# First attention of a four-layer kernel: V placed by direct DMAs, weight rounding on ScalarE, mantissas later in VectorE's step

**Profile.** How to read it: one execution, slowest core, us unless ns; L and a number is a source line. 1 busy time by engine, 2 the same in 40 slices (tenths; PEclk the granted TensorE clock), 3 DMA queues, 4 the chain that set the end, 5 groups by cost and what they waited for, 6 DMA issues and landing times. The chain is left out here.

```text
span 2043.6 us, 61795 instructions
## 1 busy us (share of the span) xinstructions
PE 1860.1 (91%) x27105; PEld 1509.4 (74%) x27105; DVE 1202.8 (59%) x1703; ACT 1083.1 (53%) x1889; POOL 724.8 (35%) x982
## 2 busy tenths in 40 slices
PE   5899869999999999997799986899999999999986
PEld 3666558887887887876678865788778878888765
DVE  7787532432323333242455435888888888888783
ACT  4566433444434444342455533677677767777661
POOL 5777600000010000010333321456555565655441
PEclk9999979999999999998799997999999999999997
DMA  6222000000000000001201004322332142223110
GB/s 189 85 74 66 32 21 1 21 21 1 21 1 21 21 1 22 1 21 39 80 27 34 18 24 128 89 65 65 85 106 60 58 118 86 65 68 114 52 48 24
DMA packets 148839, 106.03 MB, mean 52 GB/s; under 512 B 22259, under 2 KB 144984, under 8 KB 148568
## 3 DMA queue, kind: packets, MB, share of 16 engines
q1 hardware_dynamic: 148568, 102.00, 16.7%
HBM read 76.33 MB, written 25.65 MB: 50 GB/s over the span
## 5 line engine op out<-in xcount | busy, mean ns | idle before, releaser
L2203 ACT ACTIVATE E_prob<-E_ps_s,E_negmax 128x1024 f32<-128x1024 f32 x256 | 284.7, 1115 | 143.2 <-DVE E_negmax L2517 142.8
L2517 DVE TENSOR_REDUCE E_negmax<-E_ps_s 128x1 f32<-128x1024 f32 x256 | 301.5, 1219 | 87.9 <-PE E_ps_s L2022 87.7
L2524 DVE STREAM_TRANSPOSE E_prob<-E_prob 128x1024 f32<-128x1024 f32 x256 | 304.0, 1226 | 23.7 <-ACT E_prob L2203 11.4
L2041 PEld LDWEIGHTS E_ps_o<-E_prob,E_vrep 32*64 32x64 f32 x15872 | 231.9, 130 | 69.1 <-ACT E_part L2229 56.3
L2041 PE MATMUL E_ps_o<-E_prob,E_vrep 32*64 32x128 f32 x15872 | 263.7, 274 | 16.6 <-issue 7.3
L1625 ACT ACTIVATE F_raw<-F_ps,ffn_scales 128x512 f32<-128x512 f32 x128 | 88.2, 689 | 288.2 <-PE F_ps L1535 288.2
L1535 PE MATMUL F_ps<-F_ha,ffn_w_rounded 128*128 128x512 f32 x1024 | 240.5, 395 | 0.0
L1535 PE MATMUL F_ps<-F_hb,ffn_w_rounded 128*128 128x512 f32 x1024 | 240.2, 395 | 0.0
L1535 PEld LDWEIGHTS F_ps<-F_hb,ffn_w_rounded 128*128 128x128 f32 x1024 | 192.3, 188 | 46.7
L1535 PEld LDWEIGHTS F_ps<-F_ha,ffn_w_rounded 128*128 128x128 f32 x1024 | 191.2, 188 | 48.0 <-issue 1.6
L2419 POOL TENSOR_TENSOR E_part<-E_part 128x512 f32<-128x512 f32 x93 | 119.3, 1283 | 253.4 <-ACT E_part L2229 253.4
(11 more groups left out here) (293 smaller groups left out, 3942.2 us busy)
## 6 DMA issues: line engine op xcount, KB each, us to landing
E_vrep<-E_v_all SPq DMA_DIRECT2D x128, 256.0 KB, 3.0
A_w_stage<-in_L_ffn_h_wT SPq DMA_DIRECT2D x16, 512.0 KB, 4.6
E_v_all<-E_vst SPq DMA_DIRECT2D x32, 256.0 KB, 2.2
F_x<-x SPq DMA_DIRECT2D x9, 512.0 KB, 3.7
A_x<-in_x SPq DMA_DIRECT2D x16, 256.0 KB, 4.2
x<-A_x SPq DMA_DIRECT2D x16, 256.0 KB, 2.2
x<-F_x SPq DMA_DIRECT2D x8, 512.0 KB, 2.9
C_x<-x SPq DMA_DIRECT2D x16, 256.0 KB, 5.5
```

The costliest lines, as they stand in the source:

```text
L2041: mm = pe.matmul(low[64 * j:64 * j + 64, g, :], vrep[rows, slot, KB // 4 * (quarter % 2) + k, dh * j:dh * (j + 1)], prob[rows, u % 2, :, j ...
L2203: act.activation(prob[:, s // UT % 2, s % UT, j, :], ps_s[:, j, :], ACT.Exp, bias=negmax[:, at:at + 1], scale=1.0, accum_out=den[:, 2 * c ...
L2517: dve.tensor_reduce(negmax[:, at:at + 1], ps_s[:, j, :], AX.X, ALU.max, negate=True).then_inc(d_max, 1)
L2524: dve.transpose(at, at).then_inc(d_t, 1)
```

**Timings so far.**

| what | value |
|---|---|
| time, median of 3 runs | 2040.79 us (2038.08 to 2045.28) |
| profiled execution: time / span | 2045.28 us / 2043.6 us |
| busy in the span: PE, DVE, ACT, POOL | 1860.1, 1202.8, 1083.1, 724.8 us |
| first attention, 66 to 196 us: PE, DVE, ACT, POOL busy | 119.34, 108.16, 79.99, 104.29 of 130 us |
| first attention, 196 to 240 us: PE, DVE, ACT, POOL busy | 41.01, 33.46, 24.29, 34.35 of 44 us |
| granted PE clock, 0 to 25 / 25 to 75 / 75 to 100 us | 1.00 / 0.86 / 1.00 |
| a 512 KB load into `w_stage` (16 of them), issue to landing | 4.6 us, median |
| GpSimd's rounding of a chunk, 128 x 1024, 22 of them | 26.3 us in all, 1194 ns each |
| ScalarE's busiest operation here, exp of 128 x 1232 | 1230 ns each |

**Task.**

```python
x = x + tanh(g_xattn[0]) * xattn0(layernorm(x), ctx, ctx)      # 16 heads of 16, 77 context rows: the change is here
x = x + tanh(g_ffn[0])   * ffn0(layernorm(x))                  # ternary weights w1, w2, h1, h2, w3
x = x + tanh(g_xattn[1]) * xattn1(layernorm(x), ctx)
x = x + tanh(g_ffn[1])   * ffn1(layernorm(x))

def xattn0(q, k, v):
    qh, kh, vh = heads(q @ wq.T + bq), heads(k @ wk.T + bk), heads(v @ wv.T + bv)
    attn = softmax(einsum('bhqd,bhkd->bhqk', qh * SCALE, kh))
    return merge(einsum('bhqk,bhkd->bhqd', attn, vh)) @ wo.T + bo
```

**Change tried.** V is written from `v_sb` straight into `v_blk` by small DMAs, one for each head and 128-row piece (`v_pieces`); the DRAM scratch, `v_k`, the mask and the multiplies on GpSimd are gone. `v_blk` and all of `prob_all` are zeroed by VectorE at the start, after the biases and before the first statistics, and the first placing waits for that. ScalarE instead of GpSimd rounds the weight chunks, at the end of its step. VectorE's mantissa work moves behind the statistics, V and the residual in its step. The load of chunk 5 (`STAGE + 1`) moves behind the placing of the first batch's V and four loads of x. The early one-element Exp on ScalarE is gone.

```diff
--- before.py
+++ after.py
@@ -118,15 +118,7 @@
     SEG = HR * S2
     parts_of = {(g, c): range((g * C + c) * SEG // P, ((g * C + c + 1) * SEG - 1) // P + 1)
                 for g in range(RG) for c in range(C)}
-    tiles = sorted((k - ks[0], g * C + c, k) for (g, c), ks in parts_of.items() for k in ks)
-    tile_of = {(m // C, m % C, k): i for i, (_, m, k) in enumerate(tiles)}
-    runs = []
-    for i, (_, _, k) in enumerate(tiles):
-        if runs and k == tiles[i - 1][2] + 1:
-            runs[-1][2] += 1
-        else:
-            runs.append([i, k, 1])
-    v_rows = nc.dram_tensor(f"{tag}_v_rows", [2, KC * P, dh], F32, kind="Internal").ap()
+    tile_of = {at: i for i, at in enumerate((g, c, k) for (g, c), ks in parts_of.items() for k in ks)}
     CHUNKS = len(ffn.src)
     CHUNK_AT = {T: i for i, T in enumerate(CHUNK_STEPS)}
     gate = gates[:, 0, 0:1]
@@ -153,10 +145,7 @@
         obias = sb("obias", [P, D])
         kt = sb("kt", [P, 2, C, HR, S])
         v_sb = sb("v", [S, HD])
-        v_blk = sb("v_blk", [P, 2, len(tiles), HR, dh])
-        v_mask = sb("v_mask", [P, len(tiles), HR])
-        v_k = sb("v_k", [P, KC, dh])
-        warm = sb("warm", [P, 1])
+        v_blk = sb("v_blk", [P, 2, len(tile_of), RT])
         x = sb("x", [P, XR, 2, D])
         stats = sb("stats", [P, 2 * PB, 6])
         mv = sb("mv", [P, 2, 2 * PB, 2])
@@ -186,6 +175,19 @@
         ps_o = ctx.enter_context(nc.psum_tensor(f"{tag}_ps_o", [P, C, PAIR], F32))
         ps_m = ctx.enter_context(nc.psum_tensor(f"{tag}_ps_m", [P, 512], F32))
 
+        def v_pieces():
+
+            for g in range(RG):
+                for c in range(C):
+                    for j in range(HR):
+                        at = (g * C + c) * SEG + j * S2
+                        end = at + S
+                        while at < end:
+                            k, row = divmod(at, P)
+                            n = min(end - at, P - row)
+                            yield g, c, j, k, row, n, S - (end - at)
+                            at += n
+
         def v_step(b):
 
             return 2 * PB * b - 3 if b else -1
@@ -201,8 +203,7 @@
             "mask_made", "qbias_made", "kbias_made", "obias_made", "pad_zeroed"))
         stat, root_done, ln = sem("stat"), sem("root"), sem("ln")
         root_pair = sem("root_pair")
-        s_zeroed, v_stored, v_in, v_placed, s_warm = (sem(n) for n in ("v_zeroed", "v_stored", "v_in", "v_placed", "warm"))
-        s_no_v = sem("no_v")
+        s_vblk = [sem("v_placed0"), sem("v_placed1")]
         e_x, e_q, e_k, e_v, e_y = (sem(f"pe_{n}") for n in ("x", "q", "k", "v", "y"))
         e_s, e_t, e_pv, e_r = (sem(f"pe_{n}") for n in ("s", "t", "pv", "r"))
         x_taken, q_made, k_made, v_made = (sem(n) for n in ("x_taken", "q_made", "k_made", "v_made"))
@@ -212,7 +213,7 @@
         own_v, own_p = sem("own_v"), sem("own_p")
         s_gates_in, s_gates, s_ident = sem("gates_in"), sem("gates_made"), sem("ident_made")
         s_chunk = [sem(f"chunk_in{i}") for i in range(STAGE)]
-        s_scales, p_rounded, d_bits, d_worst, e_worst, d_inexact = (sem(n) for n in (
+        s_scales, a_rounded, d_bits, d_worst, e_worst, d_inexact = (sem(n) for n in (
             "scales_in", "chunk_rounded", "bits", "worst", "worst_t", "inexact_made"))
 
         STEPS = range(-12, TILES + 3)
@@ -233,7 +234,7 @@
             def load_chunk(i):
                 src = ffn.src[i]
                 if i >= STAGE:
-                    sp.wait_ge(p_rounded, i - STAGE + 1)
+                    sp.wait_ge(a_rounded, i - STAGE + 1)
                     sp.wait_ge(d_bits, i - STAGE + 1)
                 sp.dma_start(w_stage[:, i % STAGE, :].rearrange("p (k n) -> p k n", n=src.shape[2]),
                              src).then_inc(s_chunk[i % STAGE], 16)
@@ -248,18 +249,13 @@
 
             def place_v(b):
 
-                if b == 0:
-                    sp.wait_ge(s_zeroed, 32)
                 sp.wait_ge(v_made, b + 1)
-                to = v_rows[b % 2, 0:H * S2, :].rearrange("(g c j s) e -> s c g j e", g=RG, c=C, j=HR)
-                of = v_sb[:, :].rearrange("s (c g j e) -> s c g j e", c=C, g=RG, j=HR)
-                for c in range(C):
-                    for j in range(HR):
-                        sp.dma_start(to[0:S, c, :, j, :], of[:, c, :, j, :]).then_inc(v_stored, 16)
-                sp.wait_ge(v_stored, 16 * C * HR * (b + 1))
-                if b:
-                    sp.wait_ge(v_placed, b)
-                sp.dma_start(v_k[:, :, :], v_rows[b % 2].rearrange("(k p) e -> p k e", p=P)).then_inc(v_in, 16)
+                if b >= 2:
+                    sp.wait_ge(e_pv, PB * (b - 1))
+                for g, c, j, k, row, n, s0 in v_pieces():
+                    at = (HC * c + HR * g + j) * dh
+                    sp.dma_start(v_blk[row:row + n, b % 2, tile_of[g, c, k], dh * j:dh * (j + 1)],
+                                 v_sb[s0:s0 + n, at:at + dh]).then_inc(s_vblk[b % 2], 16)
 
             bq, bk, bv, bo = bias
             load_x(0)
@@ -282,15 +278,12 @@
                 load_x(n)
             load_w(3, wo, woT)
             load_ctx(1)
-            sp.wait_ge(s_no_v, 1)
-            for b in range(2):
-                sp.dma_start(v_rows[b].rearrange("(k p) e -> p k e", p=P), v_k[:, :, :]).then_inc(s_zeroed, 16)
             load_chunk(STAGE)
-            load_chunk(STAGE + 1)
+            sp.wait_ge(s_pad, 1)
             place_v(0)
             for n in range(2 * PB, XR):
                 load_x(n)
-            at = STAGE + 2
+            at = STAGE + 1
             for n in range(NP):
                 if n % PB == 1 and n // PB + 2 < B:
                     b = n // PB + 2
@@ -411,13 +404,13 @@
                     if n:
                         pe.wait_ge(o_out, n)
                     if n % PB == 0:
-                        pe.wait_ge(v_placed, b + 1)
+                        pe.wait_ge(s_vblk[b % 2], 16 * len(list(v_pieces())) * (b // 2 + 1))
                 longest = max(len(ks) for ks in parts_of.values())
                 for i in range(longest):
                     for g in range(RG):
                         ks = parts_of[g, part]
                         if i < len(ks):
-                            mm = pe.matmul(ps_o[RT * g:RT * (g + 1), part, :], v_blk[:, b % 2, tile_of[g, part, ks[i]], :, :].rearrange("p j e -> p (j e)"),
+                            mm = pe.matmul(ps_o[RT * g:RT * (g + 1), part, :], v_blk[:, b % 2, tile_of[g, part, ks[i]], :],
                                            pt[:, n % 2, ks[i], :], start=i == 0, stop=i == len(ks) - 1)
                 if part:
                     mm.then_inc(e_pv, 1)
@@ -531,8 +524,10 @@
                     act.wait_ge(o_out, n)
                 act.activation(rt[:, :, :], ps_m[:, :].rearrange("p (c w) -> p c w", c=C), ACT.Copy).then_inc(r_taken, 1)
 
-            act.wait_ge(s_warm, 1)
-            act.activation(warm[:, :], warm[:, :], ACT.Exp)
+            def round_chunk(i):
+                act.wait_ge(s_chunk[i % STAGE], 16 * (i // STAGE + 1))
+                act.activation(ffn.w[:, i * WCH:(i + 1) * WCH], w_stage[:, i % STAGE, :], ACT.Copy).then_inc(a_rounded, 1)
+
             act.wait_ge(s_qbias, 1)
             act.wait_ge(s_kbias, 1)
             k_evacuate(0)
@@ -557,6 +552,8 @@
                     k_evacuate((T + 5) // 8)
                 if not odd and 0 <= n + 3 < NP:
                     layer_norm(n + 3)
+                if T in CHUNK_AT:
+                    round_chunk(CHUNK_AT[T])
 
         @block.gpsimd
         def _(pool):
@@ -601,20 +598,6 @@
                 pool.tensor_tensor(x[:, n % XR, :, :], x[:, n % XR, :, :], spread(obias[:, :].unsqueeze(1), 1, 2),
                                    ALU.add).then_inc(r_biased, 1)
 
-            def round_chunk(i):
-                pool.wait_ge(s_chunk[i % STAGE], 16 * (i // STAGE + 1))
-                pool.tensor_copy(ffn.w[:, i * WCH:(i + 1) * WCH], w_stage[:, i % STAGE, :]).then_inc(p_rounded, 1)
-
-            def block_v(b):
-                pool.wait_ge(v_in, 16 * (b + 1))
-                if b >= 2:
-                    pool.wait_ge(e_pv, PB * (b - 1))
-                for i, k, n in runs:
-                    ins = pool.tensor_tensor(v_blk[:, b % 2, i:i + n, :, :], spread(v_k[:, k:k + n, :].unsqueeze(2), 2, HR),
-                                             spread(v_mask[:, i:i + n, :].unsqueeze(3), 3, dh), ALU.mult)
-                ins.then_inc(v_placed, 1)
-
-            pool.memset(warm[:, :], 0.0).then_inc(s_warm, 1)
             own.step(pool.memset(ident[:, :], 0.0))
             pool.affine_select(out=ident[:, :], in_=ident[:, :], compare_op=ALU.not_equal, fill=1.0,
                                base=0, pattern=[[-1, P]], channel_multiplier=1).then_inc(s_ident, 1)
@@ -623,16 +606,6 @@
                                         base=0, pattern=[[-dh, HC]], channel_multiplier=1))
```

(31 more changed lines are left out.)

**Outcome.** The kernel now needs 0.62% more time.

| | before | changed |
|---|---|---|
| time, median of 4 runs | 2040.55 us (2038.08 to 2045.28) | 2053.53 us (2051.61 to 2057.12) |
| ratio | | 1.0062, 95% interval 1.004 to 1.0086 |
| profiled execution: time / span | 2045.28 / 2043.6 us | 2047.01 / 2045.3 us |
| last residual of the first attention starts | 252.28 us | 263.56 us |
| VectorE, last layer, first to last instruction | 1241.85 to 2039.84 us | 1247.94 to 2041.59 us |

What follows compares the result with a forecast made beforehand. In the first attention VectorE, ScalarE and the DMA queue limit the start, TensorE each step from the third tile on. Late scores after chunk 5 (+7 us) and later returns (-3) sum to +4 us: 2045 us, range 2036 to 2054.

Steps and rivals of the forecast that it cites:

- the issue time of the 25 pieces: Placing one batch's V in the first attention: 25 transfers take 10.6 us, priced from four issues in 1.70 us.
- when the placing starts: V of the first batch, stored from 37.1 before, is issued from about 41 to 51.5 and lands near 54.
- The steps behind these: Chunk 5, issued near 54.5, lands near 59.5; the scores behind the first V product start near 65: +7 us.
- The start: Before the first scores: memsets add about 4.5 us, casts leaving GpSimd return about 2.5, ScalarE's rounding 1.1; scores 3 to 4 later.
- The return in the steady part: Later in the first attention: shorter mantissa steps (some 3 us), earlier roots and idle ScalarE, less late mantissas; together about -3 us.
- a charge for late mantissas: In three even steps of the first attention the mantissas follow the residual and cost part of 1.2 us each.
- earlier roots: Later in the first attention, with GpSimd relieved of casts and V blocks, roots arrive earlier; no size given.
- The way to the other side: ScalarE and VectorE catch up after chunk 5; GpSimd's relief removes most of TensorE's 11 us of gaps: about 2033 us.

**Why the range held and the sum did not.**

The forecast was 2045 us, 4 us over the kernel before, in a range of 2036 to 2054. The measured 2053.53 us lies 0.5 us inside its upper edge, 13.0 us over the kernel before, and as the 13.0 is uncertain by some 5 us, it is luck that the time lies inside. The direction and the place of the loss were right; the size was too small by a factor of three. Below, the lag of a step is how much later it starts than in the kernel before, each kernel by its one trace; it is taken at VectorE's row maxima of a tile's scores, one instruction in each of the 32 tiles.

**The main cause, shown.** One batch's V goes into `v_blk` by 25 small DMAs, whose issue takes 19.57 us of the one queue. The load of weight chunk 5 stands behind them. ScalarE waits 16.27 us and VectorE 18.21 us for it, both ahead of work that TensorE needs at once, and TensorE stops for 16.75 us. The first attention ends 11.3 us later. With the same 25 pieces written to DRAM, which leaves the sum out of the output, the issues took 9.73 us and the first attention ended only 0.3 us after the kernel before. With V placed in full as in the change, and only chunk 5's load moved ahead of the placing, the first attention ended 3.6 us late: 7.7 us are the chunk's. The late load alone, in the kernel before with its short placing, cost nothing (the first attention ended 1.2 us earlier). It takes both, the long row of issues and the load behind it.

**The step that failed: the issue time of the 25 pieces.** It was put at 10.6 us, 25 times a quarter of 1.70 us, from four stores of V to DRAM. It was 19.57 us, 0.78 us each. The price was taken from DMAs with another kind of target. The pieces to DRAM cost 0.39 us each in the mean, close to the 0.43 us of the stores; the pieces to the tile on the chip cost twice that. The rows in a piece (5 to 77, of 64 bytes each) matter less. In the changed kernel the issue of one with 77 rows took 0.76 to 0.95 us, of one with 22 rows 0.73, with 61 rows 0.64, with 17 rows 0.62 and with 16 rows 0.56 to 0.59.

The Trainium skill ("DMA: Bandwidth & Descriptors", "Why a DMA increments its semaphore by 16 and not by 1") says that such a transfer uses as many engines, up to 16, as divide the slowest dimension of both sides, and that the issuing sequencer itself writes the increments of those left unused. If these writes set the issue time, pieces of 17 and 61 rows, with one engine, would be the dearest. The trace has them at 0.62 and 0.64 us, under those of 22 and 77 rows, so it does not bear that out. And the DRAM run had the same row counts at a median of 337 ns, so the row count is not what doubled the time.

Why the pieces into `v_blk` cost more stays open. A target on the chip is not enough by itself: the four loads of x, from DRAM to the chip, were issued in 2.04 us, 0.51 us each. The pieces go from one tile on the chip to another, and whether that, the address, the shape of the target or its start partition does it was not separated.

**A second step failed the other way: when the placing starts.** The forecast moved the placing with the whole start, to 41 us. It started at 37.98, only 0.85 us later than the stores before (37.13), and the four loads of x behind it took 2.04 us instead of 2.85. The steps behind these held: the chunk was used 5.4 us after its issue (5 forecast), and TensorE's next scores followed 5.0 us after that (5.5 forecast). With an issue time of 19.57 us and the rest of its sum unchanged the forecast would have had these scores 16 us late; they started at 70.14 instead of 57.83, 12.3 us late. The kernel with its pieces written to DRAM shows the same from the other side: their 9.73 us are near the 10.6 forecast, yet the scores started at 59.83, 2.0 us late, and not 7. So two errors of opposite sign made the 4 us look better than they were; with the issue time alone put right the forecast would have been some 9 us higher.

**The start: right in kind, slightly too dear.** The memsets were put at 4.5 us and took 4.22. Of these some 2.5 us were to come back because the second root (VectorE's chain of small steps for the layer norms) would have no casts of GpSimd beside it. It did run from 18.6 to 22.1 us instead of 13.2 to 19.5, and the scores came 2.4 us late, where 3 to 4 were forecast. But the casts' move is only a part of the reason. With the roundings back on GpSimd the second root was as fast (20.1 to 23.6 us): the memsets had pushed it behind the casts, which then ran beside the first root and made two of its steps 0.88 and 0.96 us long instead of 0.16. In that kernel the scores of tile 0 came another 1.5 us later (27.64), and that is what the move is worth here.

**The return in the steady part: right in sum, not in its terms.** The forecast had 3 us given back, and put some 3 us of that, before a charge for late mantissas, on VectorE's mantissa steps: with GpSimd relieved they were to fall from 1348 ns in the mean towards the 1160 that one takes alone. They did not get shorter (groups by line, 0 to 480 us, changed kernel; the mean is 1380 ns):

```profile
L722 DVE TENSOR_TENSOR A_w_bits<-A_w_bits,A_w_stage 128x1024 int32<-128x1024 int32 x21 | 29.0, 1380 | 20.6 <-DMA A_w_stage<-in_L_ffn_h_wT 19.1 <-DMA A_w_stage<-in_L_ffn_w_wT 1.3 <-issue 0.2
```

Yet the lag fell from 12.1 us at tile 5 to 8.3 at tile 30. What gave it back are earlier roots, which the forecast named without a price. Before, in the step that needs the third batch's root, GpSimd cast a chunk first; timeline of the kernel before:

```profile
109.04 1.04 POOL L606 CAST ffn_w_rounded<-A_w_stage 128x1024 fp32r<-128x1024 f32 x1
...
111.81 1.09 ACT L481 ACTIVATE A_xn<-A_x,A_rs 128x256 f32<-128x256 f32 x2 [3.49 <-POOL A_rs L574]
...
113.52 0.44 PE L402 MATMUL A_ps_t<-ident,A_prob 128*128 128x128 f32 x2 [2.61 <-ACT A_pt L520]
...
114.01 3.53 PE L359 MATMUL A_ps_m<-A_xt,A_wq 128*128 128x256 f32 x8
```

and of the changed kernel in the same step:

```profile
122.56 1.09 ACT L474 ACTIVATE A_xn<-A_x,A_rs 128x256 f32<-128x256 f32 x2 [1.92 <-POOL A_rs L571]
...
124.28 0.41 PE L395 MATMUL A_ps_t<-ident,A_prob 128*128 128x128 f32 x2 [0.91 <-ACT A_pt L513]
...
124.77 1.97 PE L352 MATMUL A_ps_m<-A_xt,A_wq 128*128 128x256 f32 x8
```

The cast delays the root, the root delays ScalarE, and TensorE waits 2.61 instead of 0.91 us. Behind the longer wait its granted clock was 0.60 in the mean from 114 to 118 us, which is mostly the lower of its two levels (1.2 instead of 2.4 GHz), and the eight q products took 3.53 us instead of 1.97. This step alone takes 3.3 us off the lag (tile 13 to 14), and the same step of the next batch 3.4 (tile 21 to 22, waits of 2.61 and 0.81 us).

Engines' busy time, granted clock (PEclk) and DMA share in that stretch, kernel before:

```profile
core 0: us, PE busy (x) PEld busy (x) DVE busy (x) ACT busy (x) POOL busy (x), PEclk, DMA share, GB/s
114.00:118.00 4.00, 3.99 (x20) 2.87 (x24) 1.65 (x3) 1.05 (x4) 1.25 (x4) 0.60 0.01 2
```

The same step in two variants, first with the 22 roundings back on GpSimd, then with everything of the change but the direct placing:

```profile
126.56 0.66 PE L395 MATMUL A_ps_t<-ident,A_prob 128*128 128x128 f32 x2 [3.54 <-ACT A_pt L513]
...
127.05 3.75 PE L352 MATMUL A_ps_m<-A_xt,A_wq 128*128 128x256 f32 x8
```

```profile
116.54 0.41 PE L400 MATMUL A_ps_t<-ident,A_prob 128*128 128x128 f32 x2 [2.53 <-ACT A_pt L518]
...
117.02 3.35 PE L357 MATMUL A_ps_m<-A_xt,A_wq 128*128 128x256 f32 x8
```

With the 22 roundings back on GpSimd TensorE waited 3.54 us in this step, its products took 3.75, and the lag grew by 1.7 us instead of falling by 3.3; the first attention ended 4.5 us later than the change's. So the casts' move is needed. It is not enough alone: with everything of the change but the direct placing, the V blocks back on GpSimd, no cast stood ahead of the root, and TensorE still waited 2.53 us, the products took 3.35, and the lag grew from 2.0 to 5.4 us between tiles 5 and 30. What held GpSimd back there stays open.

Late mantissas were to cost part of 1.2 us in each of three steps. No trace shows that cost: with them early again the lag fell by 1.9 us from tile 5 to 30, with them late by 3.8. They do cost in one place that the forecast left out. The verdict on all mantissas is worked out behind the residual, TensorE's scores of tile 31 wait for it 2.9 us instead of 1.9, and behind that wait its granted clock was 0.50 (1.2 GHz) from 239 to 243 us and these scores took 1.41 us instead of 0.81. The lag jumps by 2.4 us there, and by 0.3 with the mantissas early. In sum the trace has the first attention end 0.9 us later with early mantissas, too little to call: the whole kernel's time points the other way, 7.7 us over the kernel before with early mantissas and 13.0 with late ones, on different chips and with intervals that overlap.

**The way to the other side did not open.** It needed ScalarE and VectorE to catch up after chunk 5. The waits of 16 and 18 us are far more than the later steps gave back (3.8 us).

**What to carry to other kernels.**

When one transfer is split into many, price the issues from DMAs with the same kind of source and of target, and then look at what stands behind them in the same queue: its lateness, not that of the split transfer, may set the time. A load that two in-order engines need ahead of their next urgent work belongs in front of any long run of issues; moving one line did it here (7.7 of 11.3 us). A helper engine with idle time can still be late where it is needed: a cast of 1 us ahead of a short chain went with a loss of 3 us in that step, though taking it away helped only together with the helper's other relief. And a sum that comes out near the measured one can hide terms that missed in both directions, so each term is checked against a trace.

**What was not expected of the hardware.**

- Issuing a small DMA cost 0.34 us (median of 100) with a DRAM target and 0.74 us with a target on the chip, for the same source rows of a tile on the chip. Loads of x, from DRAM to the chip, took 0.51 us each.
- A wait of 2.61 us on TensorE was followed by a granted clock of 0.60 in the mean over the next 4 us, mostly the lower level of 1.2 GHz, and by products that took 1.8 times as long (3.53 against 1.97 us for eight); behind a wait of 0.91 us the clock stayed at 1.00. The wait was 1.7 us longer, and the products behind it took 1.6 us more: here a short wait cost nearly as much again in what followed.
